# Four instructions of a linear-attention step reordered on three engines (8 cores, Trainium2)

## The chip, the cores and the metric

The kernel runs on the 8 cores of one Trainium2 chip. Each core takes 2 of the 16 sequences of 256 tokens; no core waits for another. The metric is the device time of the slowest core in microseconds (us). A difference under 0.3% (about 2.2 us) can't be told from none.

## The reference

Four layers stand behind one another on 16 sequences of 256 tokens and 256 features: softmax attention, a gated feed-forward layer, gated linear attention, and a second gated feed-forward layer with 4-bit weights. The change lies in the third. Cut to what matters:

```python
qkv = silu(causal_conv4(W_qkv @ x))       # per head: k, q of 128 columns, v of 2 x 128; 16 key heads, 32 value heads
q, k = l2norm(q) / sqrt(128), l2norm(k)
g, beta = -exp(A_log) * softplus(a + dt_bias), sigmoid(b)
def step(state, t):                       # one token after the other
    state = state * exp(g_t)
    delta = (v_t - state @ k_t) * beta_t
    state = state + outer(delta, k_t)
    return state, state @ q_t
y = norm_w * rmsnorm(o) * silu(W_z @ x)
out = y @ W_out.T
```

## The kernel before

The recurrence over tokens is computed in closed form for blocks of 128 tokens. For each key head (16 of them, two value heads and two sequences in each, hence four 128-wide blocks side by side in every 512-wide tile) a lower triangular matrix is inverted by doubling in seven levels, and its inverse is applied to the values. One head needs these pieces, in this order:

- `project` (the k, q and two v columns, six 512-column matmuls each), `scale_out` on ScalarE and three `conv` taps each on VectorE, `silu` on ScalarE;
- the norms: squares on GpSimd, `sums` on TensorE, `keep_sums` on ScalarE (L1287), `turn_sums` on TensorE (L1807, two transposes that wait for L1287), `norms` on ScalarE (L1295 and L1298, they wait for `turn_sums`), `rnorm` on GpSimd (L1091, it waits for L1295), `rk_cast` on TensorE (L1816), `unit_k` on VectorE (L1505);
- the decays: four `scan` instructions on VectorE (L1501). Each reads two operands from SBUF, `decays_spread` and `decay_seeds`. `off_diagonal` on GpSimd (L1097) follows the second and the fourth; then `keys` on TensorE and `matrices` on VectorE (L1515);
- the inverse: per level `level_left` on TensorE (L1940), `mask` on VectorE (L1582), `level_right` on TensorE (L1959, L1960), and `keep_x` (L1362) and `keep_t` (L1367) on ScalarE, which the next level reads;
- the solution: `first`, `residual`, `correction`, `carried`, `rows_out` on TensorE (products, L1982), each followed by a copy or an addition on ScalarE or VectorE in the same PSUM bank. `carried` on VectorE (L1611) makes the corrected rows, `round_v` on ScalarE (L1342) rounds them, and `first` for the second half waits for that. `residual` is L1600, `solved` is L1605, and `rows_out` waits for `solved` of the second half;
- the output: `gate` on TensorE (L1920, twice six 512-column matmuls), `gated` on VectorE (L1573), `out_product`, `add_out`.

The heads are pipelined. A step works on the inverse of one head (`now`), on the projections, norms and decays of the next (`ahead`), on the solution of the one before (`solving`), on the output of the one before that (`output`) and on the weights two ahead (`later`). On each engine the order inside a step is written out by hand in a function `step(n)`. An engine works through its list in order: an instruction that waits for a semaphore holds everything behind it on that engine. There are 15 steps (n = 0 to 14), and an `ending` of its own for the last heads.

GpSimd's list isn't touched. The part of it that matters, from its `step`, is

```python
ahead(rnorm)
later(kqv_low)
output(wo_low)
ahead(off_diagonal, 0)
output(y_low)
ahead(off_diagonal, 1)
```

`kqv_low` (L1069) and `wo_low` (L1110) subtract the rounded from the full weights, both operands in SBUF, 1024 and 512 elements wide; in step 14 there is no `kqv_low`, in step 1 no `wo_low`, `gated` or other output, and in step 0 no solution either. SyncE's loads wait for `off_diagonal` and for the weights' low parts of the step before.

Of the kernel before, what the change touches and what calls it, by code (L numbers as in the profile page):

```python
# [881 lines left out]
def linear_attention(nc, c, X, XT, XH, XL, scratch, w_in, w_out, taps, first_loads, MP2, moves, NH, NP):  # L882
# [12 lines left out]
    with ExitStack() as ctx:  # L895
# [82 lines left out]
        def heads_at(n):  # L978

            def of(head):  # L980
                def call(what, *which):
                    if 0 <= head < N:
                        what(head, *which)
                return call

            return of(n + 2), of(n + 1), of(n), of(n - 1), of(n - 2)
# [218 lines left out]
        def _(act):  # L1205
            a = nc.scalar

            def scale_out(m, ct):

                act.wait_ge(s["proj"], m * 4 + ct + 1)  # L1210
                if m:
                    act.wait_ge(s[f"taps_loaded{m % 2}"], (m + 1) // 2 * 16)
                if m and ct in (K, Q):

                    act.wait_ge(s["first_keys"] if m == 1 else s["kk_done"], 4 if m == 1 else m * 2 - 2)
                a.activation(cv[:, ct, :], bank[:, PB[ct], :], ACT.Copy, scale=cw[:, m % 2, ct, 3:4]).then_inc(s["conv_scaled"], 1)  # L1216

            def kqv_high(m):
                if m:
                    act.wait_ge(s["kqv_loaded"], m * 16)  # L1220

                    act.wait_ge(s["proj"], m * 4)
                cols = slice(256 if m < 2 else 0, 512)
                a.activation(wH[:, :, cols], w[:, :, cols], ACT.Copy).then_inc(s["kqv_high"], 1)  # L1224
# [45 lines left out]
            def keep_first_sums(which):  # L1270

                part = slice(64 * which, 64 * which + 64)
                act.wait_ge(s["ss_done" if which else "k_sums"], 1)
                a.activation(ssr[part, :], bank[part, WB if which else PB[K], 0:256], ACT.Copy).then_inc(s["ss_kept" if which else "k_sums_kept"], 1)

            def first_norms(which):

                act.wait_ge(s["ss_turned" if which else "k_sums_turned"], 1)
                sums = bank[:, WB if which else PB[K], 256:384].rearrange("p (t b r) -> p t b r", t=2, b=2)[:, :, :, 0]
                if which == 0:  # L1280
                    a.activation(norm[:, :].rearrange("p (b t) -> p t b", b=2), sums, ACT.Identity, bias=c["eps6"][:, 0:1]).then_inc(s["norm_done"], 1)
                else:
                    a.activation(qadd[:, 0, :, :, :], sums.unsqueeze(3).to_broadcast([P, 2, 2, 2]), ACT.Identity, scale=128e-6, bias=c["eps10"][:, 0:1]).then_inc(s["qadd_done"], 1)
# [107 lines left out]
            def step(n):  # L1391
                later, ahead, now, solving, output = heads_at(n)
                if n == 0:
                    scale_out(0, V1)
                    kqv_high(1)
                    keep_first_sums(1)
                ahead(scale_out, K)
                solving(keep_first, 0)
                if n == 0:
                    first_norms(1)  # L1400
                    silu(0, V0)
                ahead(scale_out, Q)
                if n == 0:
                    silu(0, V1)
                    for half in range(2):
                        keep_v(0, half)
                now(keep_x, 1)
                ahead(silu, K)
                now(keep_t, 1)
                ahead(scale_out, V0)  # L1410
                ahead(silu, Q)
                later(kqv_high)
                ahead(scale_out, V1)
                solving(round_v)
                now(keep_x, 2)
                now(keep_t, 2)
                ahead(keep_sums)
                solving(keep_first, 1)
                ahead(norms)
                ahead(silu, V0)  # L1420
                now(keep_x, 3)
                solving(gate, 0)
                now(keep_t, 3)
                output(wo_high)
                solving(gate, 1)
                now(z_high)
                now(keep_t, 4)
                now(keep_x, 4)
                solving(keep_o, 0)
                output(y_high)  # L1430
                now(keep_x, 5)
                ahead(silu, V1)
                solving(keep_o, 1)
                now(keep_t, 5)
                ahead(keep_v, 0)
                now(keep_whole, 6)
                ahead(keep_v, 1)
# [41 lines left out]
        def _(dve):  # L1479
# [157 lines left out]
            def step(n):  # L1637
                later, ahead, now, solving, output = heads_at(n)
                now(mask, 0)
                now(first_t)  # L1640
                if n == 0:
                    first_matrices(1, 1)
                    for lag in (1, 2, 3):
                        conv(0, V0, lag)
                output(gain_input)
                now(mask, 1)
                if n == 0:
                    for lag in (1, 2, 3):
                        conv(0, V1, lag)
                    for lv in (2, 3):  # L1650
                        identities(lv)
                ahead(conv, K, 1)
                ahead(conv, K, 2)
                ahead(conv, K, 3)
                ahead(conv, Q, 1)
                solving(residual, 0)
                ahead(conv, Q, 2)
                ahead(conv, Q, 3)
                if n == 0:
                    for lv in (4, 5, 6):  # L1660
                        identities(lv)
                solving(solved, 0)
                ahead(conv, V0, 1)
                now(mask, 2)
                ahead(conv, V0, 2)
                solving(carried)
                ahead(conv, V0, 3)
                ahead(conv, V1, 1)
                now(mask, 3)
                ahead(conv, V1, 2)  # L1670
                ahead(conv, V1, 3)
                ahead(scan, 0)
                solving(residual, 1)
                now(mask, 4)
                ahead(scan, 1)
                ahead(unit_k)
                solving(solved, 1)
                ahead(scan, 2)
                output(gated, 0)
                output(gated, 1)  # L1680
                ahead(scan, 3)
                now(mask, 5)
                ahead(matrices, 0)
                now(mask, 6)
                ahead(matrices, 1)
                output(add_out, 0)
                output(add_out, 1)
# [49 lines left out]
        def _(pe):  # L1737
# [311 lines left out]
            def step(n):  # L2049
                later, ahead, now, solving, output = heads_at(n)  # L2050
                now(level_left, 0)
                if n == 0:
                    first_sums(1)
                ahead(project, K)
                now(level_left, 1)
                solving(first, 0)
                if n == 0:
                    turn_first_sums(1)
                ahead(project, Q)
                now(level_right, 1)  # L2060
                if n == 0:
                    for half in range(2):
                        turn_v(0, half)
                solving(residual, 0)
                ahead(project, V0)
                solving(correction, 0)
                ahead(project, V1)
                now(level_left, 2)
                solving(carried)
                now(level_right, 2)  # L2070
                ahead(sums)
                solving(first, 1)
                now(level_left, 3)
                ahead(turn_sums)
                solving(gate, 0)
                now(level_right, 3)
                solving(residual, 1)
                now(level_left, 4)
                solving(gate, 1)
                ahead(rk_cast)  # L2080
                solving(correction, 1)
                output(y_turn, 0)
                now(level_right, 4)
                output(y_turn, 1)
                solving(rows_out, 0)
                now(level_left, 5)
                ahead(keys, 0)
                now(level_right, 5)
                solving(rows_out, 1)
                now(level_left, 6)  # L2090
                ahead(keys, 1)
                output(out_product, 0)
                output(out_product, 1)
                ahead(turn_v, 0)
                now(level_right, 6)
                ahead(turn_v, 1)
# [186 lines left out]
```

## Time and profile before

| | |
|---|---|
| median of 3 runs | 743.22 us (741.75 to 743.95) |
| the profiled execution | 742.03 us, span 739.9 us on its slowest core (the eight: 736.4 to 739.9 us) |
| busy, share of the span | TensorE 89%, VectorE 73%, ScalarE 59%, GpSimd 52% |
| granted TensorE clock | 1.00 from 200 to 620 us, mean of the cores 0.959 to 0.964 |
| one step of linear attention | 31.23 us (`round_v` starts at 240.40, 271.63, 302.86, ... us) |

A row of the trace has the start in us from the span's start, the duration in us, the engine, the line, the operation, the tile written and those read, and how many instructions are merged; in brackets how long the engine was idle before it and what released it. PE is TensorE, DVE VectorE, ACT ScalarE, POOL GpSimd. On PE the ends are modelled: in a dense stream the next instruction's start lies ahead of the last one's end. The steps are alike to 0.02 us, so one of them, around `round_v` at 427.80, stands for all.

### The profile page before, as it was taken

What the parts mean: (1) busy time and instruction counts of PE and PEld (TensorE: products, weight loads), DVE (VectorE), ACT (ScalarE), POOL (GpSimd) and SP (SyncE); (2) the same over time, 40 slices, a digit from 0 to 9 for tenths busy, and PEclk for the clock granted to TensorE, in tenths of its full rate; (3) what the DMA queues carried; (4) which work ended last, traced back from release to release, by engine and by line L of the source; (5) the groups of instructions that cost most, each with busy time, mean ns of one, the idle gap of its engine ahead of it and who ended that gap; (6) DMA issues with size and microseconds to landing.
All of it is one profiled execution on the core that took longest, in us unless ns stands there. A gap on an engine that the chain in (4) does not pass through costs nothing. (4 is left out here: it accounts for less than half of the span.)

```text
span 739.9 us, 15953 instructions; the slowest of 8 cores (736.4 to 739.9 us)
## 1 busy us (share of the span) xinstructions
PE 657.2 (89%) x6155; PEld 559.7 (76%) x6155; DVE 537.3 (73%) x964; ACT 436.2 (59%) x994; POOL 386.6 (52%) x395
## 2 busy tenths in 40 slices
PE   6996868768999999999999999999999999759995
PEld 4764655547788878888798887888889788648885
DVE  2694356988797887978879788787887864555554
ACT  2352526446676776767667676676766765335441
POOL 2341513435467666666667666675666554244530
PEclk9998787989999999999999999999999999969998
DMA  7700001412404033040422403224041114800000
GB/s 247 259 2 1 1 0 35 87 29 59 101 1 102 7 95 74 29 101 2 101 33 70 102 1 101 33 70 101 3 101 27 47 30 86 114 0 1 1 1 28
DMA packets 23593, 42.27 MB, mean 57 GB/s; under 512 B 5088, under 2 KB 11872, under 8 KB 22752
## 3 DMA queue, kind: packets, MB, share of 16 engines
q1 hardware_dynamic: 23248, 41.01, 22.9%
q8 instruction: 49, 0.80, 0.4%
q10 hardware_dynamic: 272, 0.26, 0.1%
q14 instruction: 24, 0.20, 0.1%
HBM read 40.64 MB, written 0.62 MB: 56 GB/s over the span
## 5 line engine op out<-in xcount | busy, mean ns | idle before, releaser
L1490 DVE SCALAR_TENSOR_TENSOR conv_out<-delta_banks,taps_head,conv_out 128x510 f32<-128x510 f32 (+2 forms) x192 | 139.7, 740 | 3.1 <-ACT conv_out L1216 0.6
L1582 DVE TENSOR_TENSOR y<-delta_banks,c_level 128x512 f16<-128x512 f32 x112 | 77.8, 694 | 45.9 <-PE delta_banks L1940 45.2
L1515 DVE TENSOR_TENSOR delta_matrices<-delta_banks,decay 128x768 f32<-128x768 f32 x60 | 54.5, 948 | 13.3 <-PE delta_banks L1839 13.3
L1216 ACT ACTIVATE conv_out<-delta_banks,taps_head 128x512 f32<-128x512 f32 x64 | 43.8, 684 | 34.0 <-PE delta_banks L1754 28.3
L1114 POOL TENSOR_TENSOR y_cols_low<-XT,y_cols_high 128x1024 fp32r<-128x1024 f32 x14 | 33.1, 2367 | 54.3 <-ACT y_cols_high L1264 54.3
L1362 ACT ACTIVATE x<-delta_banks 128x512 f16<-128x512 f32 x80 | 47.4, 592 | 22.0 <-PE delta_banks L1960 22.0
L1959 PE MATMUL delta_banks<-y,t 128*128 128x64 f16 x640 | 49.7, 195 | 8.0 <-DVE y L1582 7.8
L1959 PEld LDWEIGHTS delta_banks<-y,t 128*128 128x128 f16 x640 | 41.5, 98 | 20.2 <-DVE y L1582 12.4
L1367 ACT ACTIVATE t<-delta_banks 128x512 f16<-128x512 f32 x80 | 48.1, 602 | 12.0 <-PE delta_banks L1960 12.0
L1754 PE MATMUL delta_banks<-XT_high,w_kqv_high 128*128 128x512 f32 x120 | 52.0, 434 | 0.8 <-ACT v_rows L1308 0.8
L1084 POOL TENSOR_TENSOR qk_squares<-conv_out 128x512 f32<-128x512 f32 x32 | 33.5, 1047 | 31.9 <-ACT conv_out L1268 31.9
L1960 PE MATMUL delta_banks<-t,y 128*128 128x64 f16 x640 | 49.2, 194 | 0.0
L1754 PE MATMUL delta_banks<-XT_high,w_kqv_low 128*128 128x512 f32 x120 | 48.0, 400 | 0.0
L1754 PE MATMUL delta_banks<-XT_low,w_kqv_high 128*128 128x512 f32 x120 | 47.9, 399 | 0.0
L567 POOL TENSOR_TENSOR f_gate_up_weights<-f_values,delta_matrices 128x512 f32<-128x512 fp8e4 x16 | 23.1, 1441 | 40.8 <-DVE f_down_low L549 27.8
L1069 POOL TENSOR_TENSOR w_kqv_low<-w_kqv_head,w_kqv_high 128x1024 fp32r<-128x1024 f32 (+1 forms) x16 | 41.7, 2608 | 5.0 <-ACT w_kqv_high L1224 5.0
L1501 DVE TENSOR_TENSOR_SCAN decay<-decays_spread,decay_seeds 128x256 f32<-128x256 f32 x60 | 43.5, 728 | 0.0
L1268 ACT ACTIVATE conv_out<-conv_out 128x512 f32<-128x512 f32 x64 | 40.3, 630 | 5.1 <-DVE conv_out L1490 3.0
L1960 PEld LDWEIGHTS delta_banks<-t,y 128*128 128x128 f16 x640 | 41.6, 98 | 0.2
L1118 POOL TENSOR_TENSOR o_gain<-o_gain_in,c_mhalf 128x8 f32<-128x8 f32 x14 | 23.2, 1660 | 30.1 <-DVE o_gain_in L1530 30.0
L1899 PE MATMUL delta_banks<-w_out_high,y_cols_high 128*128 128x256 f32 x120 | 35.6, 297 | 2.6 <-DVE y_cols_low L1565 2.6
L1600 DVE TENSOR_TENSOR residual<-delta_banks,v_rows 128x512 fp32r<-128x512 f32 x32 | 22.0, 687 | 21.0 <-PE delta_banks L1982 21.0
(267 smaller groups left out, 2159.6 us busy)
## 6 DMA issues: line engine op xcount, KB each, us to landing
decays_spread<-decay_scratch SPq DMA_DIRECT2D x15, 768.0 KB, 8.0
w_kqv_head<-in_w_in SPq DMA_DIRECT2D x16, 512.0 KB, 9.0
w_z_head<-in_w_in SPq DMA_DIRECT2D x16, 256.0 KB, 6.9
w_out_head<-in_w_out SPq DMA_DIRECT2D x15, 256.0 KB, 8.2
up_words<-in_pg SPq DMA_DIRECT2D x1, 1024.0 KB, 9.6
up_words<-in_pu SPq DMA_DIRECT2D x1, 1024.0 KB, 12.0
up_words<-in_pd SPq DMA_DIRECT2D x1, 1024.0 KB, 14.2
delta_matrices<-in_sg SPq DMA_DIRECT2D x8, 128.0 KB, 6.1
```

What stands on the lines that cost most here:

```text
L1069: g.tensor_tensor(wL[:, :, cols], w[:, :, cols], wH[:, :, cols], ALU.subtract).then_inc(s["kqv_low"], 1)
L1216: a.activation(cv[:, ct, :], bank[:, PB[ct], :], ACT.Copy, scale=cw[:, m % 2, ct, 3:4]).then_inc(s["conv_scaled"], 1)
L1268: a.activation(cv[:, ct, :], cv[:, ct, :], ACT.Silu).then_inc(s["silu_done"], 1)
L1362: a.activation(halves(flat(X16), lv, 0), packed(bank[:, XB[0], :], lv), ACT.Copy).then_inc(s["x_kept"], 1)
L1367: a.activation(halves(flat(T16), lv, 1), packed(bank[:, XB[1], :], lv), ACT.Copy).then_inc(s["t_kept"], 1)
L1490: v.scalar_tensor_tensor(acc[:, :, lag:256], raw[:, :, 0:256 - lag], cw[:, m % 2, ct, 3 - lag:4 - lag], acc[:, :, lag:256], ALU.mult, ALU. ...
L1501: v.tensor_tensor_scan(D[:, k, 0:256], aspread[:, k, 0:256] if m else bank[:, SB[k], 0:256], seed[:, k, :], 0.0, ALU.mult, ALU.add).then_i ...
L1515: v.tensor_tensor(MP2[:, m % 3, 2 * b:2 * b + 2, part, :], bank[:, keys_bank(m, b, part), 0:384].unsqueeze(1).to_broadcast([P, 2, 384]), D ...
L1582: v.tensor_tensor(Y16[:, lv, :, :].rearrange("p g (b two s) -> p g b two s", two=2, s=1 << lv)[:, :, :, 0, :], bank[:, YB, :].rearrange("p ...
L1754: ins = t.matmul(bank[:, PB[ct], :], a[:, kk, ct * P:ct * P + P], b[:, kk, :], start=kk == 0 and k == 0, stop=kk == 1 and k == 2)
L1959: t.matmul(packed(bank[:, XB[0], o:o + 64], lv), T16[:, g, blocks[k]], halves(Y, lv, 0), start=True, stop=True)
L1960: last = t.matmul(packed(bank[:, XB[1], o:o + 64], lv), Y, halves(T16[:, g, blocks[k]], lv, 1), start=True, stop=True)
```

## The change

Four instructions change places within `step(n)`, in every step: on ScalarE `round_v` goes ahead of `scale_out` for the last v columns; on VectorE `carried` goes ahead of the second convolution tap of the first v columns, directly behind the mask of level 2, and the mask of level 5 ahead of the fourth scan; on TensorE the first half of `gate` goes ahead of `turn_sums`. Nothing is added or removed.

```diff
                 later(kqv_high)
+                solving(round_v)
                 ahead(scale_out, V1)
-                solving(round_v)
                 now(keep_x, 2)
...
                 now(mask, 2)
+                solving(carried)
                 ahead(conv, V0, 2)
-                solving(carried)
                 ahead(conv, V0, 3)
...
                 output(gated, 1)
+                now(mask, 5)
                 ahead(scan, 3)
-                now(mask, 5)
                 ahead(matrices, 0)
...
                 now(level_left, 3)
+                solving(gate, 0)
                 ahead(turn_sums)
-                solving(gate, 0)
                 now(level_right, 3)
```

TensorE, around the left pass of level 3 (L1940), the sums' transposes (L1807), the gate's first half (L1920) and the right pass of level 3 (L1959):

```order
 L1940 MATMUL delta_banks<-x,m 128x64 x7
+L1920 MATMUL delta_banks<-XT_high,w_z_high 128x512 [waits s_conv_done,s_z_low]
+L1920 MATMUL delta_banks<-XT_low,w_z_high 128x512
+L1920 MATMUL delta_banks<-XT_high,w_z_low 128x512
+L1920 MATMUL delta_banks<-XT_high,w_z_high 128x512
+L1920 MATMUL delta_banks<-XT_low,w_z_high 128x512
+L1920 MATMUL delta_banks<-XT_high,w_z_low 128x512
 L1807 MATMUL delta_banks<-c_ident,sumsq_rows 128x128 [waits s_ss_kept]
 L1807 MATMUL delta_banks<-c_ident,sumsq_rows 128x128
-L1920 MATMUL delta_banks<-XT_high,w_z_high 128x512 [waits s_conv_done,s_z_low]
```

The six matmuls of the gate's first half now stand ahead of the transposes on which `norms` and `rnorm` wait.

VectorE, before, from the mask of level 4 (L1582) to the matrices (L1515), and the same place after the change:

```order
592 L1582 TENSOR_TENSOR y<-delta_banks,c_level 128x32x16 [waits s_y_ready]
593 L1501 SCALAR_TENSOR_TENSOR decay<-decays_spread,decay_seeds 128x256
594 L1505 TENSOR_TENSOR k_unit<-delta_banks,conv_out 128x512 [waits s_rk_cast]
595 L1605 TENSOR_TENSOR w_solved<-delta_banks,w_first 128x512 [waits s_c2]
596 L1501 SCALAR_TENSOR_TENSOR decay<-decays_spread,decay_seeds 128x256
597 L1573 SCALAR_TENSOR_TENSOR XT<-delta_banks,c_norm_w,silu_z 128x512 [waits s_y_low,s_y_turned,s_zs_done] x2
598 L1501 SCALAR_TENSOR_TENSOR decay<-decays_spread,decay_seeds 128x256
599 L1582 TENSOR_TENSOR y<-delta_banks,c_level 128x16x32 [waits s_y_ready]
600 L1515 TENSOR_TENSOR delta_matrices<-delta_banks,decay 128x2x384 [waits s_o_done,s_off_done,s_kk_done]
```

```order
596 L1505 TENSOR_TENSOR k_unit<-delta_banks,conv_out 128x512 [waits s_rk_cast]
597 L1605 TENSOR_TENSOR w_solved<-delta_banks,w_first 128x512 [waits s_c2]
598 L1501 SCALAR_TENSOR_TENSOR decay<-decays_spread,decay_seeds 128x256
599 L1573 SCALAR_TENSOR_TENSOR XT<-delta_banks,c_norm_w,silu_z 128x512 [waits s_y_low,s_y_turned,s_zs_done] x2
600 L1582 TENSOR_TENSOR y<-delta_banks,c_level 128x16x32 [waits s_y_ready]
601 L1501 SCALAR_TENSOR_TENSOR decay<-decays_spread,decay_seeds 128x256
602 L1515 TENSOR_TENSOR delta_matrices<-delta_banks,decay 128x2x384 [waits s_o_done,s_off_done,s_kk_done]
```

Only the mask of level 5 and the fourth scan have changed places here; the rest of this stretch stands as it did.

## Rows read from the trace of the kernel before

**Rows 1.** Timeline of PE, from the carried product to level 3's right pass.
```profile
425.37 0.41 PE L1940 MATMUL delta_banks<-x,m 128*128 128x64 f16 x8
425.62 1.14 PE L1982 MATMUL delta_banks<-w_solved,delta_matrices 128*128 128x128 f32 x8
...
428.48 0.66 PE L1982 MATMUL delta_banks<-v_less_rounded,t_last 128*128 128x128 f32 x4 [0.68 <-ACT v_less_rounded L1342]
428.98 0.41 PE L1940 MATMUL delta_banks<-x,m 128*128 128x64 f16 x8
429.73 0.44 PE L1807 MATMUL delta_banks<-c_ident,sumsq_rows 128*128 128x128 f32 x2 [0.34 <-ACT sumsq_rows L1287]
429.92 0.48 PE L1920 MATMUL delta_banks<-XT_high,w_z_high 128*128 128x512 f32 x1
...
431.41 0.20 PE L1959 MATMUL delta_banks<-y,t 128*128 128x64 f16 x1
```

**Rows 2.** Timeline of PE: level 4's left pass, the rows' product, level 5's right pass.
```profile
432.86 0.40 PE L1940 MATMUL delta_banks<-x,m 128*128 128x64 f16 x8
...
436.80 1.06 PE L1982 MATMUL delta_banks<-w_solved,delta_matrices 128*128 128x128 f32 x8
...
439.69 0.20 PE L1959 MATMUL delta_banks<-y,t 128*128 128x64 f16 x1 [0.21 <-DVE y L1582]
```

**Rows 3.** Timeline of ACT over the same part of the step.
```profile
426.59 0.67 ACT L1216 ACTIVATE conv_out<-delta_banks,taps_head 128x512 f32<-128x512 f32 x1
427.80 0.63 ACT L1342 ACTIVATE v_less_rounded<-v_rows 128x512 fp32r<-128x512 f32 x1 [0.54 <-DVE v_rows L1611]
428.33 0.58 ACT L1362 ACTIVATE x<-delta_banks 128x512 f16<-128x512 f32 x1
...
430.51 0.63 ACT L1268 ACTIVATE conv_out<-conv_out 128x512 f32<-128x512 f32 x1
432.09 0.60 ACT L1362 ACTIVATE x<-delta_banks 128x512 f16<-128x512 f32 x1 [0.94 <-PE delta_banks L1960]
```

**Rows 4.** Timeline of DVE, from the carried rows to the mask of level 5.
```profile
427.08 0.68 DVE L1611 TENSOR_TENSOR v_rows<-delta_banks,v_rows 128x512 f32<-128x512 f32 x1
...
429.43 0.69 DVE L1582 TENSOR_TENSOR y<-delta_banks,c_level 128x512 f16<-128x512 f32 x1 [0.36 <-PE delta_banks L1940]
...
431.47 0.68 DVE L1501 TENSOR_TENSOR_SCAN decay<-decays_spread,decay_seeds 128x256 f32<-128x256 f32 x1
...
434.27 0.68 DVE L1501 TENSOR_TENSOR_SCAN decay<-decays_spread,decay_seeds 128x256 f32<-128x256 f32 x1
435.21 0.69 DVE L1505 TENSOR_TENSOR k_unit<-delta_banks,conv_out 128x512 f32<-128x512 f32 x1 [0.26 <-PE delta_banks L1816]
435.82 0.68 DVE L1605 TENSOR_TENSOR w_solved<-delta_banks,w_first 128x512 f32<-128x512 f32 x1
436.42 0.73 DVE L1501 TENSOR_TENSOR_SCAN decay<-decays_spread,decay_seeds 128x256 f32<-128x256 f32 x1
437.08 1.38 DVE L1573 SCALAR_TENSOR_TENSOR XT<-delta_banks,c_norm_w,silu_z 128x512 f32<-128x512 f32 x2
438.38 0.67 DVE L1501 TENSOR_TENSOR_SCAN decay<-decays_spread,decay_seeds 128x256 f32<-128x256 f32 x1
438.97 0.66 DVE L1582 TENSOR_TENSOR y<-delta_banks,c_level 128x512 f16<-128x512 f32 x1
```

**Rows 5.** Timeline of POOL beside them.
```profile
430.54 1.02 POOL L1091 TENSOR_TENSOR k_rnorm<-k_norm,c_mhalf 128x4 f32<-128x4 f32 x1 [2.15 <-ACT k_norm L1295]
431.53 2.80 POOL L1069 TENSOR_TENSOR w_kqv_low<-w_kqv_head,w_kqv_high 128x1024 fp32r<-128x1024 f32 x1
434.29 1.74 POOL L1110 TENSOR_TENSOR w_out_low<-w_out_head,w_out_high 128x512 fp32r<-128x512 f32 x1
435.99 0.62 POOL L1097 TENSOR_TENSOR decay<-decays_spread,decay 128x256 f32<-128x256 f32 x1
```

**Rows 6.** Timeline of step 0: the first scan on DVE.
```profile
154.18 2.83 DVE L1501 TENSOR_TENSOR_SCAN decay<-decays_spread,decay_seeds 128x256 f32<-128x256 f32 x1
```

**Rows 7.** Timeline of step 0: POOL at the same time.
```profile
154.12 2.35 POOL L1069 TENSOR_TENSOR w_kqv_low<-w_kqv_head,w_kqv_high 128x1024 fp32r<-128x1024 f32 x1
```

## The prediction, made before the changed kernel ran

> **What bounds it now.** I read the page's busy shares, then the waits of TensorE, then one step's timeline on all four engines. TensorE is the bound of a step: it stands still in four places only. Three of them are what the change aims at: 0.68 us ahead of the second `first`, which waits for `round_v`; 0.34 ahead of the sums' transposes [rows 1]; 0.21 ahead of level 5's right pass, which waits for its mask [rows 2]. The fourth (0.20 ahead of the v transposes) isn't touched. Taking out all three would give 1.23 x 14 steps, 17 us. So I carry one step (that of 427.80) through the change, start by start. Two distances stand behind it: a waiting engine starts 0.04 to 0.05 after the end that it waits for (429.43 after 428.98 + 0.41 [rows 1, 4]), and a dense instruction starts 0.07 to 0.1 before the end of the one ahead of it on ACT and DVE (437.08 against 436.42 + 0.73 [rows 4]).
>
> **Corrected rows, rounding.** The carried product ends at 425.62 + 1.14 = 426.76 [rows 1], so `carried` starts at 426.80 instead of 427.08 [rows 4]; DVE idles 0.3 for it, but had 0.36 to spare ahead of mask 3 [rows 4]. It ends at 427.48, `round_v` runs 427.52 to 428.15, `first` starts at 428.20: 0.28 early. ScalarE had been idle 0.54 ahead of `round_v` [rows 3], so going ahead of `scale_out` wins it nothing. It costs, though: `scale_out` (0.67 [rows 3], a start-to-start of some 0.60, estimated from the overlap) now stands between `round_v` and the x of level 2. That x starts at 427.52 + 0.53 + 0.60 = 428.65 instead of 428.33 [rows 3], ends at 429.23, and level 3's left pass starts at 429.28 instead of 428.98 [rows 1]. Both moves together: +0.30 here.
>
> **Gate ahead of the transposes.** A left pass takes 0.25 start to start (425.37 to 425.62) and the gate's half 1.49 (429.92 to 431.41) [rows 1]. The transposes start at 429.28 + 0.25 + 1.49 = 431.02 and no longer wait; level 3's right pass starts 0.19 later, 431.21, against 431.41: TensorE is 0.20 early. But the norms are 1.29 late. On ScalarE they hold what is behind them: the silu starts 0.78 behind the transposes (430.51 - 429.73 [rows 1, 3]), 431.80, level 3's x at 432.33 instead of 432.09 [rows 3]; it ends at 432.93, level 4's left pass starts at 432.97 against 432.86 [rows 2]. TensorE alone would now be 0.11 late.
>
> **What is late on GpSimd, and what it meets.** `rnorm` starts 0.81 behind the transposes [rows 1, 5]: 431.83 instead of 430.54. `rk_cast` on TensorE, over 1.5 us later, doesn't mind. What matters is the subtraction behind it. In step 0 the low weights started on POOL at 154.12 and ran 2.35, to 156.47; a scan that DVE started at 154.18 took 2.83, to 157.01, where others take 0.68 [rows 4, 6, 7]. It ended 0.54 after POOL's instruction. The same distance stands in the step: POOL's 435.99 + 0.62 = 436.61, the scan's 436.42 + 0.73 = 437.15 [rows 4, 5]. The other way round POOL waits: its 431.53 took 2.80 for 2.35, because the scan at 431.47 was 0.06 ahead [rows 4, 5, 7]. So a scan and such a POOL instruction exclude each other, and the earlier one goes first. Today the scans of a step just slip through: the first gets in 0.06 before POOL, the second starts at 434.27, 0.06 before POOL's 434.33 [rows 4, 5].
>
> Here a page of the Trainium skill speaks against the change. "SBUF — State Buffer", section "Who interferes with whom", says that a VectorE instruction with two SBUF inputs and a GpSimd instruction that reads SBUF contend for one shared port, and whichever started first keeps it to its end. By this rule the time comes out at the 750.9 worked out below, without it at the 739.4 of rival 1; the trace agrees with the rule [rows 4 to 7].
>
> After the change: mask 3 at 429.28 + 0.45, the first scan 2.04 behind it (431.47 - 429.43 [rows 4]), 431.77; it is 0.06 ahead of `rnorm`, which loses 0.45 as the subtraction did and ends at 431.83 + 1.47 = 433.30. The subtraction starts at 433.27 and ends at E = 435.62. DVE's residual and mask 4 follow level 3's right pass, 0.20 early, and the second scan is ready at 434.07: POOL has the port for 1.5 us more. The scan ends at E + 0.54 = 436.16; `unit_k` starts at 436.09 instead of 435.21, `solved` 0.61 later, 436.70 instead of 435.82 [rows 4]. It ends at 437.38, and `rows_out` on TensorE, which waits for it, starts at 437.43 instead of 436.80 [rows 2]: +0.63. On POOL the out weights follow; `off_diagonal` starts 1.04 behind the second scan's end (435.99 - 434.95 [rows 4, 5]), 437.20. The third scan starts 0.60 behind `solved`, 437.30, 0.10 too late: it ends at 437.82 + 0.54 = 438.36, `gated` starts at 438.29, and mask 5, which no longer stands behind the fourth scan, 1.30 later: 439.59 against 438.97. Level 5's right pass starts 0.72 behind its mask (439.69 - 438.97 [rows 2, 4]), at 440.31: +0.62. The moved mask thus halves the loss (0.59 more without it), but doesn't win. Behind it everything follows TensorE; I let it stand as +0.62 for the step.
>
> The other costs of the moves: the fourth scan is 0.6 later and hidden, since `off_diagonal` behind it waits for `y_low`; without that cover it would cost at most 0.6. SyncE's loads hang on that same `off_diagonal`, which shifts with the step: nothing.
>
> **The sum.** Steps 2 to 13: 12 x 0.62 = 7.4. Step 1 has a subtraction but no output, so only the late `rows_out`: +0.6. Step 14 has no subtraction: TensorE alone, -0.1 to -0.3. Step 0 and the ending: 0. Together +7.7. Against the profiled execution 742.03 + 7.7 = 749.7; that execution stands 1.2 below the median, so in medians 743.2 + 7.7 = **750.9**.
>
> **Rivals.**
> 1. *The port doesn't matter at these places, or the subtraction keeps clear.* Then level 5 decides. TensorE is 0.11 late, mask 5 starts at 438.38 + 0.1, and the wait of 0.21 goes. By starts that wait is 0.16 longer, as a left pass ends 0.16 after its successor's start (425.37 + 0.41 against 425.62 [rows 1]). So a step gains 0.10 to 0.26; 14 steps, at most 3.8: **739.4**, faster. Against it: rows 6 and 7, and the 2.80. For it: one scan only was blocked for long in this trace. 0.13.
> 2. *`rnorm` isn't held by the first scan* (it reads 4 elements per partition, or starts first, the margin being 0.06). Then E is 435.17, everything behind it 0.45 earlier: +0.17 a step, 12 x 0.17 + 0.2 - 0.3 = 1.9: **745.1**. 0.17.
> 3. *The third scan slips ahead of `off_diagonal`* (margin 0.10). Mask 5 comes 0.4 earlier, and what stays is the late `rows_out` less the wait it swallows, 0.63 - 0.37 = 0.26: 13 x 0.26 - 0.3 = 3.1: **746.3**. 0.12.
> 4. *POOL keeps the port through two instructions*, so that the scan is held by the out weights too: over 1.2 us more in 12 steps, some 22 us in all: **765**. In step 0 nothing followed on POOL, so no row excludes it. 0.05.
> 5. The change might act as named, 17 us faster: excluded but for 0.01, since ScalarE's rows show that its own queue takes back what `first` wins.
>
> My forecast has 0.46; 0.06 is left for what I don't see, on both sides. Slower by over 0.3% (above 745.4, about what a measurement can tell from none): 0.46 + 0.12 + 0.05 + a third of rival 2 + 0.02, say 0.69. Same: 0.15. Faster: 0.16. Range 742.0 to 753.5: rivals 2 and 3 and the forecast with 0.2 us a step to either side (2.6 us), without rivals 1 and 4. The forecast's own range is 748.3 to 753.5.
>
> **What would show it.** Right: a second scan of 2.1 us in steps 1 to 13 (434.07 to 436.16 in this step's terms), a third of about 1.06, `rnorm` of 1.47, the subtraction back at 2.35; level 3's left pass bound by x; no wait ahead of the transposes; a wait of 0.5 or so ahead of `rows_out`, released by `solved`; a step of 31.85 us. Wrong: scans of 0.68 throughout (rival 1, a step of 31.0), `rnorm` at 1.02 (rival 2), a third scan of 0.68 (rival 3), a second scan over 3 us (rival 4).

## The result, and the profile after

The changed kernel takes 752.89 us (median of 4 runs, 751.46 to 753.53), the kernel before beside it 743.22. The ratio is 1.0131, 95% interval 1.0104 to 1.0158: slower by 7.7 to 11.8 us. Forecast were 750.9 us and a range of 742.0 to 753.5. Runs in which one die was disturbed (its granted clock lower than the other's) are left out of all medians and ratios, and the profile of the third experiment, which comes from such a run, is read on the die that wasn't.

First the page's head for the changed kernel. VectorE is busy for 561.4 us where it was 537.3, though it has the same 964 instructions: 22.7 of the 24.1 us lie in the 60 scans with both operands in SBUF, whose mean goes from 0.73 to 1.11 us. VectorE's order, as shown with the change, has no semaphore wait on them, so this is time in which a scan waits for the port and is counted as busy.

```profile
span 750.4 us, 15953 instructions; the slowest of 8 cores (743.8 to 750.4 us)
...
PE 664.5 (89%) x6155; PEld 562.9 (75%) x6155; DVE 561.4 (75%) x964; ACT 434.1 (58%) x994; POOL 386.3 (51%) x395
```

The same stretch of a step as in [rows 1, 2], PE's timeline on core 1, with `round_v` at 433.91:

```profile
434.59 0.66 PE L1982 MATMUL delta_banks<-v_less_rounded,t_last 128*128 128x128 f32 x4 [0.40 <-ACT v_less_rounded L1342]
435.65 0.41 PE L1940 MATMUL delta_banks<-x,m 128*128 128x64 f16 x8 [0.40 <-ACT x L1362]
435.90 0.48 PE L1920 MATMUL delta_banks<-XT_high,w_z_high 128*128 128x512 f32 x1
...
437.38 0.38 PE L1807 MATMUL delta_banks<-c_ident,sumsq_rows 128*128 128x128 f32 x2
437.60 0.19 PE L1959 MATMUL delta_banks<-y,t 128*128 128x64 f16 x1
...
443.78 1.16 PE L1982 MATMUL delta_banks<-w_solved,delta_matrices 128*128 128x128 f32 x8 [0.38 <-DVE w_solved L1605]
...
446.18 0.38 PE L1839 MATMUL delta_banks<-conv_out,k_unit 128*128 128x128 f32 x2
446.69 0.20 PE L1959 MATMUL delta_banks<-y,t 128*128 128x64 f16 x1
```

The wait for the rounding is cut from 0.68 to 0.40, and there is none ahead of the transposes (L1807). Ahead of level 5's right pass (the last row) 0.13 is left of 0.21: 446.69 less 446.18 + 0.38, and its mask had ended 0.06 before. The timeline prints no wait under 0.15. In place of these waits stand 0.40 for level 2's x and 0.38 for `solved`. Now GpSimd and VectorE beside each other, to be held against [rows 4, 5], POOL first:

```profile
438.14 1.49 POOL L1091 TENSOR_TENSOR k_rnorm<-k_norm,c_mhalf 128x4 f32<-128x4 f32 x1 [3.37 <-ACT k_norm L1295]
439.61 2.39 POOL L1069 TENSOR_TENSOR w_kqv_low<-w_kqv_head,w_kqv_high 128x1024 fp32r<-128x1024 f32 x1
441.96 1.65 POOL L1110 TENSOR_TENSOR w_out_low<-w_out_head,w_out_high 128x512 fp32r<-128x512 f32 x1
443.58 0.61 POOL L1097 TENSOR_TENSOR decay<-decays_spread,decay 128x256 f32<-128x256 f32 x1
```

```profile
438.14 0.68 DVE L1501 TENSOR_TENSOR_SCAN decay<-decays_spread,decay_seeds 128x256 f32<-128x256 f32 x1
...
440.44 2.10 DVE L1501 TENSOR_TENSOR_SCAN decay<-decays_spread,decay_seeds 128x256 f32<-128x256 f32 x1
442.47 0.66 DVE L1505 TENSOR_TENSOR k_unit<-delta_banks,conv_out 128x512 f32<-128x512 f32 x1
443.05 0.68 DVE L1605 TENSOR_TENSOR w_solved<-delta_banks,w_first 128x512 f32<-128x512 f32 x1
443.65 1.09 DVE L1501 TENSOR_TENSOR_SCAN decay<-decays_spread,decay_seeds 128x256 f32<-128x256 f32 x1
```

The second scan takes 2.10 us and ends at 442.54, 0.54 behind POOL's 442.00; the third takes 1.09 and ends 0.55 behind `off_diagonal`. The step is 31.81 us long (from 211.18 to 592.95, 12 intervals of 31.73 to 31.86) against 31.23 before.

### The profile page after: what moved, and what is told of

It reads as the page before. It is cut to its first block and busy times, and to the rows that moved or that the text cites. A ratio compares the mean times of both kernels' runs of the same rounds, so it can differ in the third digit from the quotient of the medians.

```text
span 750.4 us, 15953 instructions; the slowest of 8 cores (743.8 to 750.4 us)
## 1 busy us (share of the span) xinstructions
PE 664.5 (89%) x6155; PEld 562.9 (75%) x6155; DVE 561.4 (75%) x964; ACT 434.1 (58%) x994; POOL 386.3 (51%) x395
## 5 line engine op out<-in xcount | busy, mean ns | idle before, releaser
L1582 DVE TENSOR_TENSOR y<-delta_banks,c_level 128x512 f16<-128x512 f32 x112 | 78.0, 696 | 36.5 <-PE delta_banks L1940 33.9
L1501 DVE TENSOR_TENSOR_SCAN decay<-decays_spread,decay_seeds 128x256 f32<-128x256 f32 x60 | 66.4, 1107 | 0.0
L1515 DVE TENSOR_TENSOR delta_matrices<-delta_banks,decay 128x768 f32<-128x768 f32 x60 | 54.3, 945 | 12.3 <-PE delta_banks L1839 11.4
L1216 ACT ACTIVATE conv_out<-delta_banks,taps_head 128x512 f32<-128x512 f32 x64 | 43.8, 684 | 33.4 <-PE delta_banks L1754 27.7
L1114 POOL TENSOR_TENSOR y_cols_low<-XT,y_cols_high 128x1024 fp32r<-128x1024 f32 x14 | 33.2, 2370 | 48.5 <-ACT y_cols_high L1264 48.5
L1959 PE MATMUL delta_banks<-y,t 128*128 128x64 f16 x640 | 49.5, 194 | 6.8 <-DVE y L1582 5.1
L1959 PEld LDWEIGHTS delta_banks<-y,t 128*128 128x128 f16 x640 | 42.2, 98 | 15.0 <-DVE y L1582 11.1
L1091 POOL TENSOR_TENSOR k_rnorm<-k_norm,c_mhalf 128x4 f32<-128x4 f32 x16 | 23.0, 1438 | 52.5 <-ACT k_norm L1295 52.5
L1084 POOL TENSOR_TENSOR qk_squares<-conv_out 128x512 f32<-128x512 f32 x32 | 33.4, 1045 | 32.0 <-ACT conv_out L1268 32.0
L1982 PE MATMUL delta_banks<-w_solved,delta_matrices 128*128 128x128 f32 x256 | 36.6, 286 | 6.1 <-DVE w_solved L1605 6.1
L1940 PE MATMUL delta_banks<-x,m 128*128 128x64 f16 x640 | 32.5, 194 | 9.7 <-ACT x L1362 8.5
L1940 PEld LDWEIGHTS delta_banks<-x,m 128*128 128x128 f16 x640 | 25.7, 98 | 19.9 <-ACT x L1362 15.3
```

The source lines that it names most:

```text
L1501: v.tensor_tensor_scan(D[:, k, 0:256], aspread[:, k, 0:256] if m else bank[:, SB[k], 0:256], seed[:, k, :], 0.0, ALU.mult, ALU.add).then_i ...
L1515: v.tensor_tensor(MP2[:, m % 3, 2 * b:2 * b + 2, part, :], bank[:, keys_bank(m, b, part), 0:384].unsqueeze(1).to_broadcast([P, 2, 384]), D ...
L1582: v.tensor_tensor(Y16[:, lv, :, :].rearrange("p g (b two s) -> p g b two s", two=2, s=1 << lv)[:, :, :, 0, :], bank[:, YB, :].rearrange("p ...
L1940: last = t.matmul(packed(bank[:, YB, o:o + 64], lv), M16[:, g, blocks[k]], halves(xin, lv, 0), start=True, stop=True)
L1959: t.matmul(packed(bank[:, XB[0], o:o + 64], lv), T16[:, g, blocks[k]], halves(Y, lv, 0), start=True, stop=True)
```

## The experiments

Below, a step is the distance between two `round_v` in the trace, on the slowest core unless another is named. It repeats to some 0.02 us, with an interval 0.1 shorter now and then, unless a range is given, and so separates causes more finely than the total does. A time with a plus is counted from the step's `round_v`. "The weights ahead" means that `kqv_low` stands ahead of `rnorm` on GpSimd; that swap was not run by itself on the kernel before. All short diffs are against the kernel before, unless said.

| kernel | step, us | median, us | ratio to before, 95% |
|---|---|---|---|
| before | 31.23 | 743 | |
| all four moves | 31.81 | 752.89 | 1.0131 (1.0104 to 1.0158) |
| 1 gate ahead of transposes | 32.15 | 755.83 | 1.0176 (1.0152 to 1.0199) |
| 2 `round_v` ahead of `scale_out` | 31.8; 33.5 to 34.0 | 769.73 | 1.0365 (1.0339 to 1.039) |
| 3 carried rows and mask 5 | 31.33 | 744.96 | 1.003 (1.0016 to 1.0044) |
| 4 all four, weights ahead of `rnorm` | 30.89 | 735.36 | 0.9893 (0.9867 to 0.9919) |
| 5 as 3, weights ahead | 30.57 | 731.12 | 0.985 (0.9829 to 0.9871) |
| 6 all but the move on ScalarE | 30.92 | 737.66 | 0.9934 (0.9917 to 0.9951) |
| 7 as 6, weights ahead | 30.44 | 729.58 | 0.9829 (0.9808 to 0.9849) |
| 8 as 7, silu ahead of norms | 30.19 | 726.40 | 0.9778 (0.9761 to 0.9796) |
| 9 carried rows and `round_v` | 31.52; 33.1 to 33.8 | 755.53 | 1.0169 (1.0145 to 1.0193) |
| 10 gate, weights ahead | 30.92 | 735.56 | 0.9893 (0.9864 to 0.9922) |
| 11 mask 5 alone | 30.84 | 737.17 | 0.9927 (0.9899 to 0.9954) |

**1. The gate's move alone.**
```diff
                 now(level_left, 3)
+                solving(gate, 0)
                 ahead(turn_sums)
-                solving(gate, 0)
```


> The kernel before with one of the four moves: the gate's first half ahead of the sums' transposes. Port theory: level 3's left pass stays at +1.18 behind round_v, the transposes come at 2.92 instead of 1.93, rnorm at 3.73 and the first scan at 3.67, so rnorm is held (1.5 us instead of 1.02) and the low kqv weights start 1.4 late, at 5.17; the second scan is ready at about 5.9 and blocked until 8.06 (2.1 us long), solved at 8.6 instead of 8.02, the third scan blocked behind off_diagonal (1.06 us), mask 5 at 12.1 instead of 11.17 since the fourth scan still stands ahead of it. A step of 32.1 us (+0.9), 754 us, slower than all four moves together. Rival (the port is not the cause, ScalarE held by the norms is): scans of 0.68 us, the step 0.2 shorter for the wait that goes, about 740 us.

The step is 32.15 us. DVE's timeline, `round_v` at 435.45:
```profile
441.43 2.11 DVE L1501 TENSOR_TENSOR_SCAN decay<-decays_spread,decay_seeds 128x256 f32<-128x256 f32 x1
...
444.05 0.67 DVE L1605 TENSOR_TENSOR w_solved<-delta_banks,w_first 128x512 f32<-128x512 f32 x1
444.64 1.09 DVE L1501 TENSOR_TENSOR_SCAN decay<-decays_spread,decay_seeds 128x256 f32<-128x256 f32 x1
```
PE's:
```profile
448.27 0.20 PE L1959 MATMUL delta_banks<-y,t 128*128 128x64 f16 x1 [0.72 <-DVE y L1582]
```
Both blocked scans are there, `solved` at +8.60, and PE waits 0.72 for mask 5, 0.59 more than in the changed kernel: what the prediction gave for the moved mask. One move alone brings the mechanism, and with the fourth scan still ahead of mask 5 it costs more than all four together.

**2. The rounding's move alone.**
```diff
                 later(kqv_high)
+                solving(round_v)
                 ahead(scale_out, V1)
-                solving(round_v)
```


> The kernel before with one of the four moves: round_v ahead of scale_out for the last v columns. Theory: round_v can't start earlier, since ScalarE was idle ahead of it; scale_out's 0.6 now lies between it and level 2's x, so level 3's left pass comes at +1.78 behind round_v instead of 1.18 and everything behind it 0.6 later, GpSimd and VectorE alike, so no scan is blocked. A step of 31.8 us, 751.5 us: this move alone costs as much as the whole change. Rival (the loss of the change is the port's only): no difference, 743 us.

The left pass of level 3 came at +1.75, as expected. Of steps 1 to 13 on core 6, 3 took 31.8 us and nine 33.5 to 34.0, which neither theory had; step 1 took 31.12 (29.58 on core 7). PE's timeline in one of the nine, `round_v` at 444.55:
```profile
445.23 0.66 PE L1982 MATMUL delta_banks<-v_less_rounded,t_last 128*128 128x128 f32 x4 [0.68 <-ACT v_less_rounded L1342]
446.30 0.41 PE L1940 MATMUL delta_banks<-x,m 128*128 128x64 f16 x8 [0.41 <-ACT x L1362]
447.06 0.44 PE L1807 MATMUL delta_banks<-c_ident,sumsq_rows 128*128 128x128 f32 x2 [0.35 <-ACT sumsq_rows L1287]
447.25 0.48 PE L1920 MATMUL delta_banks<-XT_high,w_z_high 128*128 128x512 f32 x1
447.57 0.40 PE L1920 MATMUL delta_banks<-XT_low,w_z_high 128*128 128x512 f32 x1
...
448.04 0.63 PE L1920 MATMUL delta_banks<-XT_high,w_z_high 128*128 128x512 f32 x1
448.47 0.63 PE L1920 MATMUL delta_banks<-XT_low,w_z_high 128*128 128x512 f32 x1
```
The 512-column matmul goes from 0.40 to 0.63 us, and from 0.23 (447.57 to 447.80, a row left out here) to 0.43 start to start. The granted clock, 1.00 in this stretch of the kernel before, is 0.97 from 400 to 500 us (core 6, busy time of the engines, PEclk, DMA):
```profile
400.00:500.00 100.00, 94.21 (x950) 81.89 (x947) 79.83 (x119) 68.05 (x161) 60.02 (x60) 0.97 0.21 60
```
So behind three waits of 0.68, 0.41 and 0.35 us the clock fell from its upper level of 2.4 GHz to 1.2 for some microseconds, in 10 of 13 steps here and in 68 of 104 on all eight cores. Why it didn't fall in the others is open. Nor was the fall the whole loss. With TensorE late the second scan came behind the out weights on POOL (453.17 against 452.61), and the port held it, against the expectation that no scan would be blocked. DVE's timeline:
```profile
453.17 1.27 DVE L1501 TENSOR_TENSOR_SCAN decay<-decays_spread,decay_seeds 128x256 f32<-128x256 f32 x1
```
It took 1.27 to 1.80 us in the nine long steps. Where on other cores the clock fell and this scan kept its 0.68, the step took 33.2 to 33.4, mostly 33.35, and a step without a fall 31.80. So a fall costs about 1.55 us, and the port up to 0.7 more. The Trainium skill, "TensorE: Matmul & The Clock Gate", section "A second HAM failure mode: psum-queue depth-cycling", says that small idle times between groups of matmuls can make the clock swing between its two levels; this run agrees.

**3. The two moves on VectorE.**
```diff
                 now(mask, 2)
+                solving(carried)
                 ahead(conv, V0, 2)
-                solving(carried)
...
+                now(mask, 5)
                 ahead(scan, 3)
-                now(mask, 5)
```


> The kernel before with the two moves on VectorE only: carried ahead of a convolution tap, mask 5 ahead of the fourth scan. Theory: round_v 0.28 earlier and with it first, level 3's left pass and all behind it; the wait ahead of level 5's right pass (0.21 by the ends, 0.37 by the starts) goes. All scans keep 0.68 us but for the third (0.73), as GpSimd and the scans shift together. A step of 30.6 us (0.65 less), 14 steps: 734.5 us. Rival (what these moves win another wait takes, as in the changed kernel): a step of 31.2 us, 743 us.

Neither came. POOL's and DVE's timelines on core 1, `round_v` at 333.93:
```profile
337.67 2.37 POOL L1069 TENSOR_TENSOR w_kqv_low<-w_kqv_head,w_kqv_high 128x1024 fp32r<-128x1024 f32 x1
```
```profile
337.94 2.65 DVE L1501 TENSOR_TENSOR_SCAN decay<-decays_spread,decay_seeds 128x256 f32<-128x256 f32 x1
```
With `carried` first, VectorE idles ahead of it, and its chain reaches the first scan at +4.01 instead of +3.67; the low weights start at +3.74, now ahead. In [rows 4, 5] the scan led by 0.06. One step of this run did otherwise. `round_v` was 0.28 late in it, the two started together at +3.73, the scan took 0.68 and the weights 2.86, and the interval that followed was 30.55 instead of 31.33. My expectation had taken VectorE to shift with the rest and overlooked its own lateness.

**4. All four moves, the low weights ahead of `rnorm`.** The diff is against the changed kernel, on GpSimd:
```diff
+                later(kqv_low)
                 ahead(rnorm)
-                later(kqv_low)
```


> The changed kernel, with the low kqv weights computed on GpSimd ahead of rnorm instead of behind it, so that they lie beside convolutions and masks and not beside scans. Port theory: the second scan is back at 0.68 us though the transposes, the norms and rnorm are as late as in the changed kernel; the wait of first rows_out for solved goes; a step of 31.0 to 31.15 us, 739 to 742 us. Rival (the late norms, rnorm and rk_cast are the cause): the step stays at 31.8 us, 752 us. If the third scan is still held by off_diagonal, the step lies at about 31.3.

The step is 30.89 us, 0.92 less than the changed kernel's, with `rnorm` at +4.23 as there. POOL's `rnorm` and DVE's second scan, `round_v` at 424.29:
```profile
428.52 1.50 POOL L1091 TENSOR_TENSOR k_rnorm<-k_norm,c_mhalf 128x4 f32<-128x4 f32 x1 [1.02 <-ACT k_norm L1295]
```
```profile
430.82 0.68 DVE L1501 TENSOR_TENSOR_SCAN decay<-decays_spread,decay_seeds 128x256 f32<-128x256 f32 x1
432.03 0.69 DVE L1505 TENSOR_TENSOR k_unit<-delta_banks,conv_out 128x512 f32<-128x512 f32 x1 [0.52 <-PE delta_banks L1816]
```
This settles the main cause: the late norms cost TensorE nothing, the place of the subtraction does. The step beats the expected 31.0 to 31.15; one part is the wait of 0.20 for X's addition, which I had left standing and which is 0.12 here.

**5. As 3, the low weights ahead of `rnorm`** (the line above swapped on GpSimd as well).

> The two moves on VectorE, with the low kqv weights ahead of rnorm on GpSimd. In the run of the two moves alone the first scan stood 4.01 behind round_v, the low weights at 3.75 had started ahead of it, and it took 2.66 us. Port theory: with the weights gone from there the first scan is back at 0.68 us and the step at 30.6 us, 14 steps of 0.65 less: 733.5 us. Rival (the late VectorE chain itself, behind the wait for the carried product, costs the gain): the step stays at 31.3 us.

The first scan is back at 0.68 us, the step at 30.57 us in all but two intervals of core 5. In these `round_v` came late once, TensorE waited 1.22 for it and 0.34 for the sums, and the clock fell. The 30.57 also says what the swap is worth by itself: experiment 3's one step with an unblocked scan, without the swap, took 30.55.

**6. All but the move on ScalarE** (three diffs of the four).

> The changed kernel without the move on ScalarE (round_v behind scale_out again). Theory: level 3's left pass 0.5 behind first, not bound by x, so everything 0.56 earlier; the second scan still blocked by the low kqv weights (about 1.6 us long) and the third behind off_diagonal. A step of about 31.2 us, 742 us, as the kernel before: the move on ScalarE alone makes up 8 of the 10 us lost. Rival (the port decides wherever level 3 stands): the step stays at 31.8 us, 752 us.

Lower than expected: 30.92 us. POOL's and DVE's timelines:
```profile
428.21 1.02 POOL L1091 TENSOR_TENSOR k_rnorm<-k_norm,c_mhalf 128x4 f32<-128x4 f32 x1 [2.92 <-ACT k_norm L1295]
429.20 2.40 POOL L1069 TENSOR_TENSOR w_kqv_low<-w_kqv_head,w_kqv_high 128x1024 fp32r<-128x1024 f32 x1
```
```profile
428.43 0.68 DVE L1501 TENSOR_TENSOR_SCAN decay<-decays_spread,decay_seeds 128x256 f32<-128x256 f32 x1
...
430.52 1.63 DVE L1501 TENSOR_TENSOR_SCAN decay<-decays_spread,decay_seeds 128x256 f32<-128x256 f32 x1
```
`rnorm` now starts 0.22 ahead of the first scan. It isn't held (1.02 instead of 1.49), so the low weights are earlier, and the second scan is blocked for 0.95 us only instead of 1.42.

**7. As 6, the low weights ahead of `rnorm`.**

> Three of the moves (not the one on ScalarE), with the low kqv weights ahead of rnorm on GpSimd. Theory: against the run with all four moves and the weights ahead (a step of 30.88 us) level 3's left pass is 0.56 earlier, so a step of 30.3 us and about 730 us. rnorm now starts ahead of the first scan and holds it to about 1.6 us, which unit_k's wait for rk_cast covers. Rival (that block isn't covered): 0.3 us a step more, 734 us.

The step is 30.44 us, the time 729.6. The block of the first scan that I expected doesn't exist: with `rnorm` at +3.79 and the scan at +4.00 the scan takes 0.68.

**8. As 7, and on ScalarE the silu ahead of the norms.**
```diff
+                ahead(silu, V0)
                 ahead(norms)
-                ahead(silu, V0)
```


> As the run with three moves and the low weights ahead of rnorm, and on ScalarE the silu of the first v columns ahead of the norms, so that level 3's x waits for the norms only. Theory: level 4's left pass 0.24 earlier, a step of 30.1 us, 727 us. Rival (TensorE finds another wait within the step): as that run, 730 us.

Level 4's left pass moved from +4.93 to +4.68, the step is 30.19 us, the time 726.4 us: the fastest of the study, 2.2% under the kernel before.

**9. Carried rows and `round_v`.** The diffs of 2 and the first half of 3.

> The kernel before with two moves, carried ahead of its tap on VectorE and round_v ahead of scale_out on ScalarE. With round_v's move alone TensorE stood still 0.68, 0.41 and 0.35 us within 2.5 us, and its granted clock fell behind that in most steps (steps of 33.5 to 34.0 us, 31.80 where it did not fall). Theory: with carried early the first of these waits is 0.40, the clock stays up, and the step is 0.3 above the kernel before, 31.5 us: 747.5 us. The first scan (4.25 behind round_v) and the low weights (4.3) are close; if the weights are first, the scan is blocked and the step is 0.5 us more, 32.1 us, 755 us. Rival (the two waits behind round_v are enough for the clock to fall): steps of 33.5 us, 770 us.

Most intervals are 31.51 to 31.54, as the theory has it. But the waits are 0.40, 0.40 and 0.35 and the clock fell nevertheless in some: on core 7 in intervals of 33.07, 33.72, 33.07 and 33.62, on core 6 in one of 33.78, in 25 of 104 on all cores. In those of 33.07 all scans kept 0.68 to 0.72, so the fall alone cost 1.55; in the longer ones the second scan was blocked (1.65 to 1.80). So the shorter first wait makes the fall rarer and doesn't end it; my 747.5 us was 8 too low.

**10. The gate's move with the low weights ahead of `rnorm`.**

> The gate's first half ahead of the sums' transposes, and the low kqv weights ahead of rnorm on GpSimd; nothing else. The same move with the weights behind rnorm gave a step of 32.15 us and 755.8 us. Port theory: the second scan is back at 0.68 us and the step is 0.25 under the kernel before, 30.95 us, 739.5 us. Rival (the late norms and rnorm hold the step in themselves): 32 us, 755 us.

The step is 30.92 us where the same move without the swap gave 32.15. DVE's second scan, `round_v` at 421.94:
```profile
427.90 0.68 DVE L1501 TENSOR_TENSOR_SCAN decay<-decays_spread,decay_seeds 128x256 f32<-128x256 f32 x1
```
POOL's one swap is worth 1.23 us a step here. The gate's move and the swap together gain 0.31; by experiments 3 and 5 nearly all of it is the move's.

**11. Mask 5 alone.**

> The kernel before with mask 5 ahead of the fourth scan, alone. Theory: only the wait ahead of level 5's right pass goes, 0.21 us by the ends and 0.37 by the starts; the scans keep their 0.68 us. A step of 30.86 to 31.0 us, 738 to 740 us. Rival: the matrices, 0.6 us behind the later scan, hold the keys, and the step is back at 31.2 us, 743 us.

The step is 30.84 us: the gain is 0.39, the whole wait by the starts, and the matrices hold nothing up.

## Why the prediction was right, and where it was off

**The port.** Right, and by the rows predicted: a second scan of 2.10 us (forecast 2.09), a third of 1.09 (1.06), `rnorm` 1.49 (1.47), the subtraction 2.39 (2.35), a step of 31.81 (31.85). Experiments 4 and 10 show it as the cause: one swap on GpSimd, far from all four moves, gives back 0.92 and 1.23 us a step. The wait ahead of `rows_out` came, released by `solved`, but as 0.38 for the forecast "0.5 or so". The one for mask 5 stayed, at 0.13. Of the rivals, 1 is what happens in experiment 4; 2, 3 and 4 didn't occur. The third scan was 0.07 behind `off_diagonal` (443.65 against 443.58), so rival 3 was missed by as little as the prediction feared.

**The single moves.** The rounding's move costs what was said: level 3's left pass 0.56 to 0.57 later. In the whole it costs 0.45 with the weights ahead (experiments 4 and 7: 30.89 against 30.44) and 0.89 with them behind (31.81 against 30.92), since there it also lets the first scan start with `rnorm`, which is then held (experiment 6). The remark that it "wins nothing" was right. The gate's move gives 0.31 with the port clear (with the swap) and costs 0.92 with it blocked. Mask 5's move was put at the wait by its starts, 0.37, and gave 0.39. `carried` gives 0.27 with the port clear (30.84 in experiment 11 against 30.57 in 5, where the swap is in too) and, with mask 5, costs 0.49 where the weights stand behind `rnorm` (31.33 against 30.84).

**The sum.** +7.7 was forecast and about 9.7 measured (7.7 to 11.8). In the trace of core 1, step 1 is 0.83 longer (29.82 against 28.99; forecast 0.6) and the 12 intervals behind it together 7.3 (forecast 7.4 for twelve). Step 1 was sized too small because TensorE waited 0.50 for `solved` there already, so nothing took up the delay: the wait is 1.30 now. Step 14 got 0.04 shorter (29.15 to 29.11, mean of the cores), not 0.1 to 0.3. The mean span of the eight cores of the profiled executions grew by 8.1 us (738.4 to 746.5), about what the steps give (8.2). The slowest core grew by 10.5 there and by 9.7 in the medians, since the cores now lie 6.6 us apart instead of 3.5. Those 1.6 to 2.4 us of spread are what the sum had put at nothing. They lie ahead of the steps and behind them: from the last `round_v` to the end, core 1 takes 109.4 us before and 111.5 after, core 0 takes 111.4 before and 108.1 after. No run separates what makes it; it stays open.

**The first rival's size.** It said at best 0.26 a step with the port clear; experiment 4 gave 0.34. The wait for X's addition, 0.08 shorter there, is as large as the difference. (Its 14 steps make at most 3.6 us, not 3.8.)

## What to carry to other kernels

When two engines share something, the question for a moved instruction isn't only who waits for it, but what it will now lie beside: here 1.3 us of lateness that TensorE didn't wait for cost 0.92 us a step, through a neighbour's subtraction. Before an instruction goes ahead in an in-order list, look whether the engine was idle there; if it was, the move can win nothing and costs the one that it overtakes. Several improvements that each look small or harmful may hang on one place: with the subtraction moved as well, the same moves went from 9.7 us slower to 7.9 us faster.

## What the runs showed of the hardware

A scan and a GpSimd instruction that reads SBUF exclude each other, and which is first is decided by hundredths: leads of 0.06 us decided it in [rows 4, 5, 6, 7], and a scan that lost took up to 2.15 us longer. The Trainium skill, "SBUF — State Buffer", section "Who interferes with whom", says that the first one holds the port for its whole instruction. For the long subtractions the traces agree; for `rnorm` (4 elements per partition) the measurement decides otherwise: started 0.22 us ahead of a scan, it ran 1.02 us and the scan took its usual 0.68 (experiment 6). In every run a scan 0.12 us or more behind `rnorm` took 0.66 to 0.69. Started within 0.02 us of it (the changed kernel, experiments 1, 4 and 10), the scan held `rnorm` for 0.47 us. The likely reading, not tested, is that `rnorm` needs the port at its start only.

TensorE's clock fell behind three short waits close together (0.68, 0.41, 0.35 us: in 68 of 104 steps on eight cores, experiment 2; 0.40, 0.40, 0.35: in 25 of 104, experiment 9). Where two stood there or fewer (0.68 and 0.34 before; 0.40 and 0.40 in the changed kernel) it fell in none of the same steps, but for the one of experiment 5 whose first wait was 1.22. No run separates the number of the waits from their sum. A fall by itself cost 1.55 us, more than the waits (1.44 and 1.15 in sum), and up to 0.7 more where it let a subtraction start ahead of a scan.
